# In the last layer, VectorE takes each token's maximum from the fp32 logits, and eight bf16 products that served only for it are dropped

## The diff under test

The four products per batch for the tokens' maxima are gone. VectorE instead reduces each tile of fp32 logits in its bank, and turns the sign of that one column at once; `shift` of a tile now waits for the sign of its own tile, and no longer for those of all four. The reductions stand in VectorE's list between the `lower` steps. The slots' maxima are found as before.

```diff
@@ -1585,12 +1585,20 @@
 
     def cast_token(dve, b):
         dve.wait_ge(tokenT_ok, b + 1)
-        upto(dve, top_mm, TOPS * b)
+        upto(dve, top_mm, T * b)
         nc.vector.tensor_copy(tokenT_bf[:, :], tokenT[:, b, :]).then_inc(tokenT_bf_ok, 1)
 
-    def take_top(dve, b, i):
-        dve.wait_ge(top_mm, TOPS * b + i + 1)
+    def take_slot_top(dve, b, i):
+        dve.wait_ge(top_mm, T * b + i + 1)
         nc.vector.reduce_max(top[:, b, i:i + 1], ps[:, BK_TOP + i % 2, :], AXX).then_inc(top_ok, 1)
+
+    def take_token_top(dve, b, i):
+
+        dve.wait_ge(logit_mm, T * b + i + 1)
+        nc.vector.reduce_max(top[:, b, T + i:T + i + 1], ps[:, BK_LOGIT + i % 2, :], AXX).then_inc(top_ok, 1)
+        dve.wait_ge(top_ok, TOPS * b + T + i + 1)
+        nc.vector.tensor_scalar(minus_top[:, b, i:i + 1], top[:, b, T + i:T + i + 1], -1.0, None, ALU.mult).then_inc(
+            minus_top_ok, 1)
 
     def take_row_means(dve):
 
@@ -1610,11 +1618,6 @@
             last = nc.vector.tensor_scalar(spread[:, i * P:i * P + P], core.ident_bf[:, :], top[:, b, i:i + 1], None,
                                            ALU.mult)
         last.then_inc(spread_ok, 1)
-
-    def negate_tops(dve, b):
-
-        dve.wait_ge(top_ok, TOPS * (b + 1))
-        nc.vector.tensor_scalar(minus_top[:, b, :], top[:, b, T:2 * T], -1.0, None, ALU.mult).then_inc(minus_top_ok, 1)
 
     def lower(dve, b, i):
 
@@ -1717,7 +1720,7 @@
     def shift(act, b, i):
 
         act.wait_ge(logit_mm, T * b + i + 1)
-        act.wait_ge(minus_top_ok, b + 1)
+        act.wait_ge(minus_top_ok, T * b + i + 1)
         upto(act, turned_mm, T * b + i - 1)
         nc.scalar.activation(shifted[:, i % 2, :], ps[:, BK_LOGIT + i % 2, :], ACT.Identity,
                              bias=minus_top[:, b, i:i + 1]).then_inc(shifted_ok, 1)
@@ -1764,9 +1767,8 @@
             pe.wait_ge(tokenT_bf_ok, b + 1)
             pe.wait_ge(slotT_first_ok, 3)
         upto(pe, top_ok, TOPS * b + i - 1)
-        lhs, rhs = (slotT_bf, tokenT_bf) if i < T else (tokenT_bf, slotT_bf)
-        c = i % T * P
-        nc.tensor.matmul(ps[:, BK_TOP + i % 2, :], lhs[:, c:c + P], rhs[:, :], start=True, stop=True).then_inc(top_mm, 1)
+        nc.tensor.matmul(ps[:, BK_TOP + i % 2, :], slotT_bf[:, i * P:i * P + P], tokenT_bf[:, :], start=True,
+                         stop=True).then_inc(top_mm, 1)
 
     def spread_slot_top(pe, b):
         pe.wait_ge(spread_ok, b + 1)
@@ -1821,7 +1823,7 @@
     def contract(pe, b, half):
         pe.wait_ge(w2_ok, FF // P)
         if half:
-            pe.wait_ge(top_ok, TOPS * B - 1)
+            pe.wait_ge(top_ok, TOPS * (B - 1) + T)
         for j in range(FF // P):
             pe.wait_ge(hidden_ok, 4 * b + j + 1)
             for e in (2 * half, 2 * half + 1):
...
@@ -2047,14 +2048,17 @@
                     moe.normalize_unit(dve, 0)
                 if t == TOKEN_0 + 1:
                     moe.cast_token(dve, 0)
-                if 0 <= t - TOP_0 < moe.TOPS:
-                    moe.take_top(dve, 0, t - TOP_0)
+                if 0 <= t - TOP_0 < T:
+                    moe.take_slot_top(dve, 0, t - TOP_0)
                     if t - TOP_0 == T - 1:
                         moe.place_slot_top(dve, 0)
-            moe.negate_tops(dve, 0)
+            moe.take_token_top(dve, 0, 0)
+            moe.take_token_top(dve, 0, 1)
             moe.lower(dve, 0, 0)
+            moe.take_token_top(dve, 0, 2)
             moe.lower(dve, 0, 1)
             att.take_out(dve, 1)
+            moe.take_token_top(dve, 0, 3)
             moe.lower(dve, 0, 2)
             moe.lower(dve, 0, 3)
             att.add_out(dve, 1)
@@ -2063,16 +2067,17 @@
             moe.normalize_unit(dve, 1)
             moe.cast_token(dve, 1)
             for i in range(T):
-                moe.take_top(dve, 1, i)
+                moe.take_slot_top(dve, 1, i)
             moe.place_slot_top(dve, 1)
-            for i in range(T, moe.TOPS):
-                moe.take_top(dve, 1, i)
-            moe.negate_tops(dve, 1)
-            for i in range(2):
-                moe.lower(dve, 1, i)
+            moe.take_token_top(dve, 1, 0)
+            moe.take_token_top(dve, 1, 1)
+            moe.lower(dve, 1, 0)
+            moe.lower(dve, 1, 1)
             moe.keep_slot_out(dve, 0)
-            for i in range(2, T):
-                moe.lower(dve, 1, i)
+            moe.take_token_top(dve, 1, 2)
+            moe.lower(dve, 1, 2)
+            moe.take_token_top(dve, 1, 3)
+            moe.lower(dve, 1, 3)
             moe.divide_slots(dve, 1)
             moe.take_out(dve, 0)
             moe.take_out(dve, 1)
@@ -2297,12 +2302,8 @@
             moe.find_top(pe, 1, 2)
             moe.find_top(pe, 1, 3)
             moe.logits(pe, 1, 0)
-            moe.find_top(pe, 1, 4)
-            moe.find_top(pe, 1, 5)
             moe.logits(pe, 1, 1)
             moe.spread_slot_top(pe, 1)
-            moe.find_top(pe, 1, 6)
-            moe.find_top(pe, 1, 7)
             moe.contract(pe, 0, 1)
             moe.turn_logits(pe, 1, 0)
             moe.logits(pe, 1, 2)
```

More of the change, by code:

```diff
@@ L1875, in soft_mixture @@
     stages.cast_token = cast_token
-    stages.take_top = take_top
+    stages.take_slot_top = take_slot_top
+    stages.take_token_top = take_token_top
     stages.place_slot_top = place_slot_top
     stages.shift = shift
-    stages.negate_tops = negate_tops
     stages.divide_slots = divide_slots
@@ L1913, in soft_mixture @@
     stages.slots_turned = slots_turned
-    stages.TOPS = TOPS
     return stages
```

## The computation

```python
def _L1_ffn_ref(x, gamma_x, gamma_slot, slot_embeds, w1, w2):
    ...
    xn = rms_norm(x, gamma_x)
    se = rms_norm(slot_embeds, gamma_slot)
    logits = jnp.einsum('bsd,etd->bset', xn, se)
    dispatch = jax.nn.softmax(logits, axis=1)
    slots = jnp.einsum('bsd,bset->betd', xn, dispatch)
    h = jax.nn.gelu(slots @ w1, approximate=False)
    processed = h @ w2
    combine = jax.nn.softmax(logits.reshape(b, s, e * t), axis=-1)
    out = jnp.einsum('bnd,bsn->bsd', processed.reshape(b, e * t, d), combine)
    return out
```

## Where the time went without the edit

| | before |
|---|---|
| median of 3 runs | 220.72 us (220.29 to 235.24) |
| the profiled execution, its own time | 221.4 us |
| its span on the slowest core (core 6) | 219.7 us |
| spans of the 8 cores | 214.8 to 219.7 us |
| TensorE busy (core 6) | 196.9 us, 90% |
| VectorE busy | 154.2 us, 70% |
| ScalarE busy | 119.6 us, 54% |

### Profiler output for the unedited kernel

One profiled execution on the slowest core, in us unless ns is written; L12 is line 12 of the kernel. 1 busy time (PEld: TensorE's weight loads), 2 busy tenths in 40 slices (PEclk: granted clock), 3 DMA queues, 4 the chain that ended last, 5 costly groups with the idle time before them and its releaser, 6 DMA issues.

```text
span 219.7 us, 3778 instructions; the slowest of 8 cores (214.8 to 219.7 us)
## 1 busy us (share of the span) xinstructions
PE 196.9 (90%) x1276; PEld 104.2 (47%) x1276; DVE 154.2 (70%) x512; ACT 119.6 (54%) x218; POOL 58.8 (27%) x85
## 2 busy tenths in 40 slices
PE   6699999998889799989699999979688999899991
PEld 2355674674456334333233333432224666469591
DVE  2369679859695767998879998785375863854435
ACT  2126306630267783587587787784735847294400
POOL 5330321122300316633323433344510130000203
PEclk9999999999999999999999999995999999999999
DMA  5696200000227432517400000000000000000101
GB/s 123 170 195 194 70 7 0 0 0 0 73 89 202 116 99 71 162 64 181 113 3 4 3 6 0 4 5 2 0 3 0 0 0 3 0 0 3 48 1 48
DMA packets 11827, 11.32 MB, mean 52 GB/s; under 512 B 1568, under 2 KB 10016, under 8 KB 11808
## 3 DMA queue, kind: packets, MB, share of 16 engines
q1 hardware_dynamic: 11520, 11.02, 18.4%
q10 hardware_dynamic: 288, 0.07, 0.2%
HBM read 7.15 MB, written 3.67 MB: 49 GB/s over the span
## 4 chain that ended last, share of the span: by engine, by line
PE 63%; DVE 11%; ACT 10%; issue 5%; DMA 4%; SPq 4%; POOL 2%; POOLq 0%; DVEq 0%; ACTq 0%
PE ps L149 8%; PE ps L1297 7%; ACT e_space L1141 5%; PE ps L1229 4%; PE ps L1828 3%; PE ps L1818 3%; PE ps L1202 3%; PE ps L1800 3%; PE ps L526 3%; SPq L929 3%; DMA att_q_stack<-att_top_rows_turned 2%; PE ps L1845 2%; PE ps L512 2%; DMA x<-in_x 2%; PE ps L494 2%
## 5 line engine op out<-in xcount | busy, mean ns | idle before, releaser
L1141 ACT ACTIVATE e_space<-ps 128x512 f32<-128x512 f32 x80 | 43.2, 595 | 16.1 <-PE ps L1229 15.8
L1090 POOL TENSOR_SCALAR_AFFINE_SELECT e_space<-e_space 128x512 f32<-128x512 f32 (+1 forms) x40 | 21.8, 544 | 42.8 <-ACT e_space L1141 42.8
L1229 PE MATMUL ps<-att_q_stack,att_k_stack 52*128 52x512 bf16 (+3 forms) x128 | 24.9, 311 | 2.2 <-DMA att_q_stack<-att_top_rows_turned 1.6
L1247 PE MATMUL ps<-att_k_stack,att_q_stack 48*128 48x512 bf16 (+3 forms) x128 | 23.8, 301 | 1.2 <-ACT att_k_stack L1128 1.2
L1297 PE MATMUL ps<-e_space,att_v 128*32 128x512 f32 (+3 forms) x256 | 23.9, 471 | 0.0
L1005 DVE CUSTOM_DVE_ANT_0 att_masked<-ps,future 128x512 bf16<-128x512 f32 (+2 forms) x36 | 16.6, 510 | 2.6 <-PE ps L1247 2.5
L1229 PEld LDWEIGHTS ps<-att_q_stack,att_k_stack 52*128 52x128 bf16 x128 | 7.4, 94 | 19.8 <-issue 13.0
L149 PE MATMUL ps<-prep_space 128*128 128x512 bf16 x36 | 12.4, 491 | 2.1 <-DVE prep_space L935 2.1
L1009 DVE TENSOR_REDUCE att_top<-ps 128x2 f32<-128x1024 f32 x10 | 12.1, 1223 | 2.3 <-PE ps L1259 2.2
L1593 DVE TENSOR_REDUCE moe_top<-ps 128x1 f32<-128x512 f32 x16 | 10.4, 685 | 3.7 <-PE ps L1769 3.7
L149 PE MATMUL ps<-future 128*128 128x512 bf16 x42 | 11.9, 380 | 1.0 <-DVE att_top L1012 0.8
(11 more groups left out here) (223 smaller groups left out, 409.5 us busy)
## 6 DMA issues: line engine op xcount, KB each, us to landing
att_laid_out<-prep_space SPq DMA_DIRECT2D x4, 384.0 KB, 3.6
att_q_stack<-att_laid_out SPq DMA_DIRECT2D x6, 192.0 KB
att_k_stack<-att_laid_out SPq DMA_DIRECT2D x6, 192.0 KB
att_laid_out<-prep_space SPq DMA_DIRECT2D x4, 256.0 KB, 3.1
x<-in_x SPq DMA_DIRECT2D x2, 256.0 KB, 7.0
w<-in_w SPq DMA_DIRECT2D x2, 256.0 KB, 5.7
att_laid_out<-prep_space SPq DMA_DIRECT2D x4, 128.0 KB, 3.2
late_space<-in_place SPq DMA_DIRECT2D x1, 384.0 KB
```

Source lines behind the costliest of these rows:

```text
L1090: nc.gpsimd.affine_select(blocks, blocks, pattern, ALU.is_ge, 0.0, 0, -1).then_inc(causal_ok, 1)
L1141: nc.scalar.activation(e[:, j, i * N:i * N + N], ps[:, score_bank(k) + i, :], ACT.Exp, scale=DH ** -0.5).then_inc(exp_ok, 1)
L1229: product = nc.tensor.matmul(ps[:, score_bank(k) + i, at:at + N - tile * P], k_stack[score_rows(i), b, pair, tile * P:tile * P + P], q_sta ...
L1247: product = nc.tensor.matmul(top_bank(t, i)[:, c:c + (qt + 1) * P], q_stack[side_rows(i), b, head // 2, qt * P:qt * P + P], k_stack[side_r ...
```

## Timing with the edit

Change in run time: +0.95%.

| | before | after |
|---|---|---|
| median of 7 runs | 220.56 us (219.47 to 236.02) | 222.70 us (220.94 to 236.92) |
| the profiled execution, its own time | 221.4 us | 222.7 us |
| spans of the 8 cores | 214.8 to 219.7 us | 217.5 to 221.0 us |
| TensorE / VectorE / ScalarE busy, slowest core | 196.9 / 154.2 / 119.6 us | 193.5 / 155.4 / 119.9 us |

After takes 1.0095 times the time of before, with a 95% interval of 1.0052 to 1.0139: about 2.1 us more. The times above 230 us belong to executions in which some cores ran at a lower clock; the ratio leaves them out.

What follows compares the result with a forecast made beforehand. The prediction held TensorE nearly always busy, with the end set by turns of TensorE, VectorE and ScalarE around two banks of logits. Its terms, 2.3 - 1.7, were taken as about +0.5 us, so 221.2 us, range 219.2 to 223.2 us.

Steps and rivals of the forecast that it cites:

- The stretch ahead of the logits: Before batch 0's logits: dropping the reduction before the attention's last scaling, 0.18 us plus 0.34 us issue time, gains about 0.4 us.
- a loss of 2.3 us net: Batch 0, first logits to division: four reduction-and-sign pairs, about 3.3 us, delay the division 2.3 us, 0.4 us gain counted.
- the gap of 1.76 us before the first lower: VectorE's idle time in batch 0, forecast to take up part of the new reductions, with about 0.7 us more later.
- The rival reading: Experiment's theory 2, no chance given: each tile's longer bank path paces the loop; without shifts waiting, division returns to 9.8-10.8 us.
- a gain of 1.7 us: Batch 1: shifts need not wait for all four maxima, contract's second half 1.5 us sooner, batch 0's outputs about 1.7 us sooner.
- the likeliest case: Whole kernel: batch 0's loss less batch 1's gain, about +0.5 us, so 221.2 us; within 2% given 0.94.
- the other cases: 219.5 us if batch 0's new VectorE work mostly fell into waits; 225.5 us if batch 1's loop were delayed likewise; no separate chances.

## Review

### Why the prediction was right in its direction and too small in its size

**What happened.** The kernel became 0.95% slower (ratio 1.0095, interval 1.0052 to 1.0139; 220.56 to 222.70 us). The main cause is VectorE's list in batch 0. VectorE makes the same sixteen reductions to maxima per core before and after, at about 0.69 us each, and its busy time hardly changes (154.2 and 155.4 us). But four of them, each now with a sign of 0.15 us behind it, moved from ahead of the first fp32 logits of the last layer to the stretch between these logits and the division of the slots' sums, where VectorE had been busy 6.68 of 9.76 us. Its busy time there rose by 3.05 us, and the division came 2.97 us later: the subtractions of the slots' maxima (`lower`) came later, TensorE's logits of tiles 2 and 3 wait for them, and so its last gatherings started 2.63 us later (10.85 instead of 8.22 us from the first logits); the other 0.34 us came because VectorE then arrived last. With the reductions and signs kept at their places but read by nobody, 2.70 us of the 2.97 remained; with them left out, the division was back at 9.76 us. With the change in batch 0 alone the end came 2.99 us later after the first logits.

**The stretch ahead of the logits: about 0.4 us gained was forecast, and at full clock it holds.** The forecast added a reduction's 0.18 us and 0.34 us of issue time, which is 0.52, and took about 0.4. On cores whose granted clock was 1.00 there, the stretch from the cast of the tokens to the first logits took 10.23 to 10.25 us with batch 0's four products (four cores of before, two of the kernel with the change in batch 1 alone) and 9.87 to 9.88 us without them (cores of the experiments' kernels): 0.36 us. In the profile of after itself no core had the full clock there (0.73 to 0.94 on all eight, and 0.73 to 0.86 on four of before). At 0.73 the stretch took 12.84 us before and 12.74 to 12.75 after, about 0.1 us less. The gain is smaller than the scatter between cores, whose first logits start up to 5 us apart.

**Batch 0: a loss of 2.3 us net was forecast, 2.97 - 0.36 = 2.6 us came.** The mechanism was as told: the reductions fill VectorE's list up to the division, the gap of 1.76 us before the first lower takes up only part of them (it starts 0.97 us later), and a reduction that stands ahead of a lower waits for logits that hang on the lower before it. That wait was 1.22 us. Moving this one reduction behind the lower gave 0.60 us back. The term was about 0.3 us too small. The rival reading, that each tile's path through its bank (reduction, sign, shift, lower) paces the loop, accounts for 0.27 us in batch 0: so much went away when no shift waited for its reduction and none shared a bank with it.

**Batch 1: a gain of 1.7 us was forecast, 0.65 us came. This is the step that failed**, and it makes about two thirds of the difference between the forecast +0.5 us and the measured +2.1 (1.05 of 1.6 us). The first part of it was right: without the products the second half of contract starts 1.61 us sooner after the division (1.5 forecast). And 1.70 us is what batch 1 gains when the reductions are left out altogether. With them, 1.05 us is given back in the loop behind contract, and not to VectorE's work: with the reductions made and read by nobody, batch 1 keeps its full gain. It goes to the shifts' waiting. The third shift waits 1.07 us for its reduction and sign; dispatch and combine of the second tile are ready but stand behind it in ScalarE's list; and TensorE, which may not turn the third tile before that combine has read its bank, idles 1.27 us instead of 0.27. The forecast told what the shifts no longer wait for, the maxima of all four tiles, and put at nothing what the third and fourth now wait for and what stands behind them. With the third and fourth shifts put behind the combines of the tiles before them, TensorE's wait was 0.41 us and the end came 0.49 us sooner.

The Trainium skill's page "PSUM — Partial Sum Buffer", section "Engine vs sequencer instructions", says that the queues of ScalarE, VectorE and GpSimd are strictly first in, first out. The traces agree. ScalarE stood idle for 1.07 us with a ready dispatch behind the waiting shift. VectorE stood idle for 1.22 us, until 171.28 us, with a lower behind the waiting reduction whose shift had ended at 170.20 us (ScalarE, after, core 0):

```profile
169.51 0.69 ACT L1725 ACTIVATE layer_space<-ps,moe_minus_top 128x512 f32<-128x512 f32 x1 [0.17 <-DVE moe_minus_top L1600]
```

**The sum.** -0.36 + 2.97 - 0.65 = +1.96 us by the marks, beside the 2.1 us of the ratio; with 0.1 instead of 0.36 us ahead of the logits it is +2.2. The forecast's own sum, 2.3 - 1.7, is +0.6, taken as about +0.5. The measured 222.70 us lay inside the range of 219.2 to 223.2 us, near its upper end, but the likeliest case, 221.2 us, was low by the two terms above: the loss was four times the forecast one, and it was the width of the range that held it. Neither of the other cases came: VectorE's work did not fall into waits (219.5 us), and batch 1 did not lose as well (225.5 us).

**What stays open.** How much of batch 0's remaining 2.1 us (2.70 less the 0.60 of the swapped place) could be won by other places in the list wasn't tried. The swap was made with the shifts' waits in force and the 2.70 us without them, so that this difference is an estimate. In batch 1, 0.56 of the 1.05 us given back remain behind the reordering of ScalarE's list; no run tells how much of them, and of the 0.27 us in batch 0, is the shifts' waiting for their signs and how much is that reduction and shift read one bank in turn.

### What to carry to other kernels

Work saved on the busiest engine is worth what that engine's own waits leave of it: here eight products left TensorE, which was 90% busy, and the kernel became slower. Work moved to a later place in the list of a half-idle engine can cost nearly its full length if the new place lies between two points where that engine is waited for: here 3.05 us of VectorE's work cost 2.97 us. The place counts as well as the length: the same work cost 2.37 us with one reduction moved behind a lower. Whoever follows a loop over several engines has to write down the list of every engine in it, the one that the change does not touch as well: about half of the gain that went missing in batch 1 stood behind two waiting shifts of ScalarE. Where a value is needed by the next stage at once, look at what stands behind its consumer in that engine's list before the producer is moved later.

### What the runs showed of the hardware

From the first fp32 logits on, the eight cores of a profiled execution kept the same schedule to 0.04 us over 44 us, but for a core whose clock was still low at the first logits. Different kernels with the same instructions up to a mark reached it at the same time as well: batch 0's division came at 9.75 to 9.77 us before, without the reductions, and with the change in batch 1 alone, and at 12.73 to 12.75 us with the full change, with the change in batch 0 alone, and with ScalarE's list of batch 1 reordered. So differences of 0.3 us can be read from one profile by counting from a common mark, where whole times, which scatter by 1 to 2.5 us, would need many runs. The marks before it are worse: from the cast to the first logits the cores of one execution differ by up to 2.9 us (9.87 to 12.74 us with the third reduction moved), and the mean granted clock over this stretch goes with it (1.00 at 9.87 us, 0.85 at 11.37 us, 0.73 at 12.74 us).
